# The path for tails right behind the branch, each path with its own copy of the FFN

## What was changed

On each engine the path for tails is now the body of `If`, directly behind the branch, and the general path is the body of `Else`. The integer is turned round to fit: it was 1 for the general path and is now 1 for the path for tails. The FFN for groups 1 to 4, which stood behind the two branches, is now a function `rest()`, and both bodies end with a call of it, so that its code stands twice. The instructions of the chosen path and their order on each engine are otherwise the same. The diff for TensorE, whole, and for VectorE's flag; the other engines' are alike.

```diff
-        def wants_full(engine):
+        def tails_do(engine):
             engine.wait_ge(s_setup, SETUP)
-            return engine.value_load(headkeep[0:1, 0:1], min_val=0, max_val=1)
+            return engine.value_load(tailsdo[0:1, 0:1], min_val=0, max_val=1)
...
-            nc.vector.tensor_copy(headkeep[:, :], headmax[:, :]).then_inc(s_setup, 1)
+            nc.vector.tensor_scalar(tailsdo[:, :], headmax[:, :], -1.0, 1.0, ALU.mult, ALU.add).then_inc(s_setup, 1)
...
-            with pe.If(wants_full(pe)):
+            def rest():
+                for j in range(1, FGROUPS):
+                    for t in range(FT):
+                        ffn_tile(j, t)
+                for n in TILES_BESIDE[FGROUPS]:
+                    for c in range(FT):
+                        down(n, c)
+
+            with pe.If(tails_do(pe)):
+                scores(0, 0)
+                job(0, "A1")
+                pe.wait_ge(s_vones, VALUES_SET)
+                job(0, "A2")
+                for i in range(LOOP_FROM):
+                    step(0, i)
+                pe.wait_ge(s_split["wo"], KT)
+                with pe.Fori(0, GROUPS - 1) as g:
+                    for i in range(LOOP_FROM, STEPS):
+                        step(g, i)
+                    for i in range(LOOP_FROM):
+                        step(g + 1, i)
+                for i in range(LOOP_FROM, STEPS):
+                    step(GROUPS - 1, i, True)
+                for part_of in AT_LAST:
+                    if part_of == "H":
+                        attend(GROUPS - 1, STEPS - 1)
+                    elif isinstance(part_of, int):
+                        ffn_tile(0, part_of, True)
+                    else:
+                        job(GROUPS, part_of)
+                rest()
+            with pe.Else():
                 for name in ("wg", "wo"):
                     pe.wait_ge(s_split[name], KT)
                 pe.wait_ge(s_pjlo, len(HEAD))
...
                 for t in range(FT):
                     ffn_tile(0, t)
-            with pe.Else():
-                scores(0, 0)
-                job(0, "A1")
...
-                    else:
-                        job(GROUPS, part_of)
-
-
-            for j in range(1, FGROUPS):
-                for t in range(FT):
-                    ffn_tile(j, t)
-            for n in TILES_BESIDE[FGROUPS]:
-                for c in range(FT):
-                    down(n, c)
+                rest()
```

More of the change, by code:

```diff
@@ L80, in build @@
         coef_a = sb(es, "coef_a", [128, B], F32)
-        headkeep = sb(es, "headkeep", [1, 1], I32)
+        tailsdo = sb(es, "tailsdo", [1, 1], I32)
         headmax = sb(es, "headmax", [1, 1], F32)
@@ L577, in _, with load_residual_tile, store_tile @@
                 sp.sem_inc(s_kept[s], 16)
[L578 to L600, removed]
+            def rest():
+                def load_residual_tile(n):
+                    if n >= 2:
+                        sp.wait_ge(s_yo, n - 1)
+                    sp.dma_start(xr[n % 2][0:OTILES[n], :], x1_flat[128 * n:128 * n + OTILES[n], :]).then_inc(s_xr[n % 2], 16)
+                def store_tile(n):
+                    sp.wait_ge(s_yo, n + 1)
+                    sp.dma_start(out_flat[128 * n:128 * n + OTILES[n], :], yo[n % 2][0:OTILES[n], :]).then_inc(s_out[n % 2], 16)
+                for n in range(2):
+                    load_residual_tile(n)
+                for j in range(1, FGROUPS + 1):
+                    for n in TILES_BESIDE[j]:
+                        if n == TILES_BESIDE[j][-1] and j + 2 < FGROUPS:
+                            next_x1(j + 2)
+                        store_tile(n)
+                        if n + 2 < len(OTILES):
+                            load_residual_tile(n + 2)
+                for s in range(2):
+                    sp.wait_ge(s_out[s], 16 * len(OTILES[s::2]))
+            with sp.If(tails_do(sp)):
                 for b in range(NB):
@@ L636, in _ @@
                 load_down(range(10, FT))
[L638 to L657, removed]
+                rest()
+            with sp.Else():
+                sp.wait_ge(s_pjlo, len(HEAD))
+                sp.wait_ge(s_mb, 1)
+                full_loads(0)
+                with sp.Fori(0, B - 1) as b:
+                    full_store(b)
+                    full_loads(b + 1)
+                full_store(B - 1)
+                first_pieces()
+                with sp.Fori(0, GROUPS - 2) as g:
+                    for unit in STAGES:
+                        behind_decoding(g, *unit, False)
+                for unit in STAGES:
+                    behind_decoding(GROUPS - 2, *unit, True)
+                all_kept()
+                phase_barrier(sp)
+                load_x1(0)
+                load_gate_up(range(FT))
+                load_down(range(FT))
+                next_x1(1)
+                next_x1(2)
+                sp.sem_inc(s_stored, 1)
+                rest()
         @block.gpsimd
@@ L755, in ffn_tile, with rest @@
                 up_sum(j, t)
[L757 to L763, removed]
-                for t in range(FT):
-                    ffn_tile(0, t)
-            with pool.Else():
+            def rest():
+                for j in range(1, FGROUPS):
+                    for t in range(FT):
+                        ffn_tile(j, t)
+                for n in tiles_done(FGROUPS, 0):
+                    rms_tile(n)
+                hidden_lo(FGROUPS - 1, FT - 1)
+                for n in TILES_BESIDE[FGROUPS]:
+                    rms_tile(n)
+            with pool.If(tails_do(pool)):
                 for i in range(LOOP_FROM):
@@ L777, in _ @@
                     ffn_tile(0, t)
-            for j in range(1, FGROUPS):
-                for t in range(FT):
-                    ffn_tile(j, t)
-            for n in tiles_done(FGROUPS, 0):
-                rms_tile(n)
-            hidden_lo(FGROUPS - 1, FT - 1)
-            for n in TILES_BESIDE[FGROUPS]:
-                rms_tile(n)
+                rest()
+            with pool.Else():
+                with pool.Fori(0, B) as b:
+                    pool.wait_ge(f_ln, 3 * b + 3)
+                    nc.gpsimd.tensor_tensor(rstd[0:L, 0:1], var[0:L, 0:1], halfpow[0:L, 0:1], ALU.pow).then_inc(f_pow, 1)
+                pool.wait_ge(f_pow, B)
+                phase_barrier(pool)
+                ffn_rstd(0)
+                for t in range(FT):
+                    ffn_tile(0, t)
+                rest()
         @block.scalar
@@ L956, in ffn_tile, with rest @@
                 tanh_gate(j, t)
-            with act.If(wants_full(act)):
+            def rest():
+                act.wait_ge(s_stored, 1)
+                for j in range(1, FGROUPS):
+                    for t in range(FT):
+                        ffn_tile(j, t)
+                for n in tiles_done(FGROUPS, 0):
+                    square(n)
+                hidden_hi(FGROUPS - 1, FT - 1)
+                for n in TILES_BESIDE[FGROUPS]:
+                    square(n)
+            with act.If(tails_do(act)):
+                act.wait_ge(s_vones, 2)
+                job_hi(0, "A0")
+                for i in range(AHEAD):
+                    exp_step(0, i)
+                job_hi(0, "A1")
+                job_hi(0, "A2")
+                for i in range(LOOP_FROM):
+                    step(0, i)
+                with act.Fori(0, GROUPS - 1) as g:
+                    for i in range(LOOP_FROM, STEPS):
[5 more added lines that the diff above has]
+                for part_of in AT_LAST:
+                    if part_of == "T3":
+                        job_hi(GROUPS, "T3")
+                    elif isinstance(part_of, int):
+                        ffn_tile(0, part_of)
+                rest()
+            with act.Else():
                 act.wait_ge(s_vones, 2)
@@ L1323, in ffn_tile, with rest @@
                     mT_lo(j + 1, m)
-            with dve.If(wants_full(dve)):
+            def rest():
+                for j in range(1, FGROUPS):
+                    for t in range(FT):
+                        ffn_tile(j, t)
+                for n in tiles_done(FGROUPS, 0):
+                    mean_square(n)
+                times_up(FGROUPS - 1, FT - 1)
+                for n in tiles_done(FGROUPS, 0):
+                    output_tile(n)
+                for n in TILES_BESIDE[FGROUPS]:
+                    mean_square(n)
+                    output_tile(n)
+            with dve.If(tails_do(dve)):
+                job_lo(0, "A0")
+                for i in range(AHEAD):
+                    row_max(0, i)
+                job_lo(0, "A1")
+                job_lo(0, "A2")
+                for i in range(LOOP_FROM):
+                    step(0, i)
+                scales_cast()
+                with dve.Fori(0, GROUPS - 1) as g:
+                    for i in range(LOOP_FROM, STEPS):
+                        step(g, i, cycle=g)
+                    for i in range(LOOP_FROM):
+                        step(g + 1, i, cycle=g)
+                for i in range(LOOP_FROM, STEPS):
```

(12 more changed lines are left out.)

## The computation

```python
x = x + tanh(g_xattn[0]) * xattn(layernorm(x), ctx_2048, mask_BxS2_bk0, norm_w, wq, wk, wv, wo, wg)
x = x + tanh(g_ffn[0]) * ffn(layernorm(x), gate_up_packed, gate_up_scales, down_packed, down_scales)

# xattn: 16 heads of 32
x = rmsnorm(hidden_states, norm_w)
q, k, v = x @ wq.T, memory_tokens @ wk.T, memory_tokens @ wv.T     # split into heads
attn = einsum('blhd,bmhd->bhlm', q, k) * scale
attn = nan_to_num(softmax(where(memory_mask, attn, -inf)))
out = einsum('bhlm,bmhd->blhd', attn, v).reshape(B, L, C) @ wo.T
return sigmoid(x @ wg.T) * out

# ffn
gate, up = split(x @ w_gu.T)        # w_gu, w_down: 4-bit codes times a scale for each group of 128
y = (silu(gate) * up) @ w_down.T
return y / sqrt(mean(y * y) + EPS)
```

## Where the time went without the edit

| | before |
|---|---|
| median of 3 runs | 650.4 us |
| profiled execution, its own time | 651.23 us |
| its span | 649.4 us |
| mean granted TensorE clock | 0.938 of full speed |
| TensorE matmuls busy | 582.3 us, 90% of the span |
| VectorE, ScalarE, GpSimd busy | 474.4, 322.8, 223.6 us |
| share of the chain of waits: TensorE, VectorE, "issue" | 51%, 21%, 10% |
| DMA queues named "instruction" | 24 packets of 0.39 MB, 26 packets of 0.21 MB |
| granted clock, 20 to 40, 40 to 60, 60 to 80, 80 to 100 us | 0.82, 0.75, 0.74, 1.00 |
| TensorE busy in the same stretches | 10.24, 15.93, 18.60, 19.14 us |

### Profiler output for the unedited kernel

The page is one execution under the profiler, slowest core; times in us unless marked ns, Lnnn a source line. Parts: engine busy times, 40 slices in busy tenths (PEclk is TensorE's granted clock), DMA queues, the critical chain, the costliest instruction groups (busy, mean ns, idle before and its releaser), DMA issues.

```text
span 649.4 us, 12494 instructions
## 1 busy us (share of the span) xinstructions
PE 582.3 (90%) x4154; PEld 511.7 (79%) x4154; DVE 474.4 (73%) x1062; ACT 322.8 (50%) x865; POOL 223.6 (34%) x242
## 2 busy tenths in 40 slices
PE   1549998989989899989999898898999998999996
PEld 0448987978869888789788677697898897899984
DVE  6835596776878857878666588899889789877731
ACT  3634445433455433455334563475665666666620
POOL 5630013000120000120000254486776676776730
PEclk9959798889989989897899898989999999999999
DMA  7460014433244332224245400650210110001111
GB/s 261 170 180 3 1 63 153 133 126 98 73 136 144 114 99 64 110 83 141 76 168 211 143 2 25 198 219 1 75 33 33 36 71 1 33 34 34 32 50 32
DMA packets 26842, 59.37 MB, mean 91 GB/s; under 512 B 3624, under 2 KB 3752, under 8 KB 26792
## 3 DMA queue, kind: packets, MB, share of 16 engines
q1 hardware_dynamic: 26792, 58.76, 27.0%
HBM read 39.62 MB, written 19.14 MB: 90 GB/s over the span
## 4 chain that ended last, share of the span: by engine, by line
PE 51%; DVE 21%; issue 10%; POOL 8%; ACT 8%; DMA 1%; DVEq 0%; POOLq 0%; ACTq 0%; SPq 0%
PE bank L314 19%; PE bank L1622 14%; PE bank L1635 10%; PE bank L1526 3%; ACT probs L839 2%; PE bank L1502 2%; POOL ctxT_lo L673 2%; DVE vb_lo L1041 2%; POOL hT_lo L723 2%; DVE part_gate L1271 2%; DVE nmax L1073 2%; DVE pT_lo L1078 2%; DVE xn L1068 2%; DVE hidden L1286 1%; PE bank L1513 1%
## 5 line engine op out<-in xcount | busy, mean ns | idle before, releaser
L1622 PE MATMUL bank<-mT_hi,wgu 128*128 128x320 f32 x440 | 141.6, 332 | 15.2 <-DVE part_up L1271 4.9
L1622 PE MATMUL bank<-mT_lo,wgu 128*128 128x320 f32 x440 | 134.7, 316 | 0.0
L839 ACT ACTIVATE probs<-bank,nmax 100x96 f32<-100x96 f32 x256 | 66.1, 342 | 133.3 <-DVE nmax L1073 133.3
L1622 PEld LDWEIGHTS bank<-mT_hi,wgu 128*128 128x128 f32 x440 | 85.2, 194 | 29.1 <-DVE part_up L1271 7.8
L1622 PEld LDWEIGHTS bank<-mT_lo,wgu 128*128 128x128 f32 x440 | 85.6, 195 | 3.5
L730 POOL TENSOR_TENSOR part_gate<-part_gate 128x320 f32<-128x320 f32 x55 | 57.0, 1037 | 80.3 <-DVE part_gate L1271 80.3
L919 ACT ACTIVATE part_up<-bank,scale 128x320 f32<-128x320 f32 x110 | 57.3, 521 | 48.9 <-PE bank L1622 48.9
L1271 DVE SCALAR_TENSOR_TENSOR part_up<-bank,scale,part_up 128x320 f32<-128x320 f32 x110 | 58.5, 545 | 19.9 <-ACT part_up L919 18.4
L678 POOL TENSOR_TENSOR rstd<-var,halfpow 100x1 f32<-100x1 f32 x16 | 9.1, 567 | 180.9 <-DVE var L1063 180.9
L919 ACT ACTIVATE part_gate<-bank,scale 128x320 f32<-128x320 f32 x110 | 52.1, 528 | 28.0 <-PE bank L1622 27.5
L1271 DVE SCALAR_TENSOR_TENSOR part_gate<-bank,scale,part_gate 128x320 f32<-128x320 f32 x110 | 55.4, 543 | 13.9 <-ACT part_gate L919 11.3
(11 more groups left out here) (130 smaller groups left out, 1557.3 us busy)
## 6 DMA issues: line engine op xcount, KB each, us to landing
gate_up_scratch<-left SPq DMA_DIRECT2D x12, 512.0 KB, 5.8
down_scratch<-left SPq DMA_DIRECT2D x12, 512.0 KB, 3.6
wgu<-gate_up_scratch SPq DMA_DIRECT2D x11, 512.0 KB, 6.8
words<-in_packed SPq DMA_DIRECT2D x18, 256.0 KB
xn<-in_x SPq DMA_DIRECT2D x16, 200.0 KB
xa<-in_x SPq DMA_DIRECT2D x16, 200.0 KB
x_scratch<-gate SPq DMA_DIRECT2D x16, 200.0 KB
ctx_raw<-in_ctx_tail SPq DMA_DIRECT2D x4, 768.0 KB, 8.2
```

The costliest lines, as they stand in the source:

```text
L839: last = nc.scalar.activation(probs[i % 2][:, cols], SC[i % HPG][0:L, cols], ACT.Exp, bias=nmax[:, i % 4, b:b + 1])
L1622: last = nc.tensor.matmul(product_bank(j, t, i, k)[:, 0:TG], wgu[t][:, k, 128 * i:128 * i + 128], mT[j % 2][half][:, k, :], start=half == ...
```

## On the chip

Faster: a run takes 1.1% less time than it did.

The change made the kernel about 1% faster. The median went from 649.82 us to 640.82 us over 4 runs each (646.8 to 651.42 before, 640.21 to 642.37 after); the ratio of the two sets of runs is 0.9894, with a 95% interval from 0.9862 to 0.9926, that is 4.8 to 9.0 us. The two profiled executions took 651.23 and 640.99 us, with spans of 649.4 and 638.8 us.

The account below looks back on a forecast made before the run. It took TensorE to bound the kernel around the branch. It gave 650.4 - 8.5 + 1.7 as 642.2 and took 643 us, as part of the lead may be lost; range 637.5 to 649.5 us, 8 times in 10.

Parts of the forecast that it names:

- late code behind the taken jump: TensorE at the branch: both idle pieces, 3.06 and 6.00 us, are the cost of jumping to the second path.
- the loss in later waits: Behind the branch: part of the lead may be lost later, so 643 us was taken instead of 642.2.
- the large gap: TensorE amid the scores: 6.00 us of code arriving late behind SyncE's loads, all of which should go.
- the first gap: TensorE at the branch: 3.06 us for the flag's load and the jump; 1.3 stays, 1.8 is saved.
- the jump at the end: End of the chosen path, on the engine ending last: jumping over the general path costs 1.7 us.
- The rival forecast: Jump at the end meets both gaps, 3.06 + 6.00 us, only 6.00 saved: 653.5 us; no separate chance given.
- the clock: TensorE's 24 products behind the scores, 5.20 us before: a warmer clock saves 0.7 us, half of 1.4.
- the copied FFN: FFN for groups 1 to 4, in both paths: same instructions in the same order, no time counted.

## Looking back

### Why the prediction was right, and where it was not

**The main cause.** TensorE's code for the chosen path came late behind the jump to it, and now it does not. Before, TensorE stood still for 3.06 us at the jump and for 6.00 us again 28 matmuls later, both with no releaser in the trace; after, both are 0, and the 24 matmuls that follow the scores (called products below) begin 8.94 us earlier. With TensorE alone put back to the old order both gaps returned (2.00 and 6.33 us) and the kernel took 650.54 us against 648.85 us for the kernel before beside it, a ratio of 1.0016 (0.9976 to 1.0056). With the order turned on TensorE alone, and its FFN copied, the ratio was 0.9929 (0.9895 to 0.9963).

**Right: direction and place. Near in size, in part by luck.** The forecast was 643 us, 7.4 us below before, by late code behind the taken jump. The runs moved by 6.9 us by the ratio (0.9894) and by 9.0 us by the medians, to 640.82 us, and the traces put the difference where the forecast had it. But the terms are added up wrongly: 650.4 - 8.5 + 1.7 is 643.6, not 642.2, so the 643 us leave no room for the loss in later waits that they were meant to hold. And the two traced runs are 10.24 us apart, where the terms save 6.8: the number came near the medians in part because most runs of the kernel before are shorter than the one that was read.

**Right: the large gap waits behind SyncE's loads.** The forecast read the 6.00 us as code that arrives late behind the loads issued from 32.89 us on. With these loads held back to 40.64 us and the jump left as it was, the gap was 1.96 us and the ratio 0.9958 (0.9931 to 0.9985). The same hold in the kernel after the change gained nothing (641.0 us).

**Wrong: that the jump by itself costs the large gap.** The forecast read both gaps as the cost of the taken jump. Two kernels that still take it kept the first gap (2.47 and 2.11 us) and lost the large one: with the FFN copied and the order kept the kernel took 643.5 us (0.9903), and with 40 matmuls that are never run, put ahead of the chosen path, 643.45 us (0.9922). With 128 such matmuls the gap came back behind the same 28th matmul (4.04 us, ratio 0.9998). So code comes in blocks. The jump waits for its target's block, 2.0 to 3.3 us in these traces, and then for the next one as soon as the first is used up. In the kernel before the target stood 28 matmuls ahead of its block's end, so the next block, which took until 41 to 42 us behind the loads, was needed at about 38 us. With 40 matmuls put ahead the late block still came at 40 to 41 us and was not missed. How much of the gain of the whole change is due to the order, and how much to the place to which the code moved, the timed runs do not tell: the copy alone comes within their noise (0.9864 to 0.9942 against 0.9862 to 0.9926). In the traces the order saves the first gap besides, and the 24 products begin at 36.34 us instead of 38.57.

**Mis-sized: what stays of the first gap.** The forecast kept 1.3 of the 3.06 us for the load of the flag, by SyncE's passage of the branch, and saved 1.8. TensorE kept next to none and saved the whole 3.06: it started its first matmul behind the branch at 33.86 us, before the last one ahead of it had ended. The flag was complete at 31.13 us, and TensorE's work ahead of the branch ran until 33.92, time enough to do the load and the branch under it.

**Mis-sized: the jump at the end.** The forecast charged 1.7 us for the jump over the general path. From the start of the last VectorE instruction to the end of the span it took 0.50 us more than before. The time outside the span grew too, from 1.83 to 2.19 us (651.23 - 649.4 and 640.99 - 638.8), but it is 2.08 us (644.28 - 642.2) also with the FFN copied and the order kept, where the chosen path ends without a jump. So the jump is worth about 0.5 us. The rival forecast, that this jump meets both gaps, 653.5 us, did not come about. At the end the kernel's loads and stores take only 11.9% of the DMA engines' time (620 to 640 us); that this is why is likely, not shown.

**Mis-sized: the clock.** The forecast counted 0.7 us for the 24 products; they took 4.29 us where they had taken 5.20. Before, the granted clock was 0.55 of full speed over them (45.3 to 50.5 us); after, it was 0.50 until 38.8 us, the lower of its two levels, 1.2 and 2.4 GHz, and 0.94 from there to 40.7. But the 12 products ahead of the branch took 2.40 us where they had taken 1.88: single ones went from 0.28 to 0.41 us from 32.23 us on, with a granted clock of 0.50 from 32.2 to 33.9, and before only from 33.09 on. About 0.4 us is the balance.

**Missed: what the copy is for.** The forecast took the copied FFN for neutral and its jump at the end for a cost. It keeps the gain: with the paths turned but the FFN standing once behind both, the jump moved into the middle of the FFN, cost TensorE 5.88 us there beside the loads of the down weights, and left the kernel at 648.81 us, a ratio of 1.0009 (0.9982 to 1.0037). And it moves the code: alone, with the old order, it took the kernel to 643.5 us. Nor was the lead lost in later waits, as was feared; it grew from 8.94 to 11.10 us by the last VectorE instruction.

**Open.** With TensorE alone turned, three of nine runs took under 640 us and six took 643 to 646 us; only one of the three was traced. Whether late code of another engine makes the difference was not seen. It can be of that size: with 128 matmuls put into TensorE's code, VectorE stood still for 4.16 us ahead of its first piece behind the jump (vb_lo), 2.6 us of them after that piece's input (vb_hi) had ended at 36.69 us; in the five other traces with that jump it was at most 0.97 us. Nor was it seen why the kernel before itself took between 642.22 and 651.53 us beside the experiments; only one of its longer runs was traced.

### What to carry to other kernels

Put the path that is taken directly behind its branch and let its one jump stand at its end, with what follows both paths copied into each; where a jump must be, put it where the DMA engines are idle, since here the code came late behind the loads (6.00 us, and 1.96 us with the loads held back). An idle piece called issue on the busiest engine, with no releaser and a fixed number of instructions behind a jump, points to code that comes late; holding the loads back, or moving the code by instructions that are never run, tells it apart from a wait for data. A small edit that gains without touching the work may have gained by where it moved code: with 40 matmuls that are never run the kernel took 643.45 us, with 128 it took 648.07.

### What the runs showed of the hardware

- A taken jump to far code cost TensorE 2.00 to 3.34 us before its first matmul in the six kernels traced with one at the branch. The Trainium skill, page "Advanced Engine Details and Errata", section "Control Flow Timing", gives about 51 ns for a branch that is always taken and about 108 ns for a compare-and-branch. The gaps here are 18 to 31 times the larger of the two; that the difference is the fetch of the target's code fits the packets of q8, but no row shows the branch by itself.
- The block after the target's came into use up to 7.5 us after the first (44.04 after 36.56) while loads filled the DMA engines, and 2.8 us after it (39.52 after 36.70) with the loads held back. The gap was 4.04, 6.00 and 6.33 us in three kernels with the same code on TensorE behind the branch.
- In straight code the same loads held up nothing here: after the change one packet of q8 came at 35 to 36 us, while the loads took 84.2% of the DMA engines' time (33 to 41 us), with no idle time of TensorE beside it.
